# A graph network on one core: a finer count in stage 1, one instruction for three sums, and own sums moved ahead in the third layer

## What was changed

Three things change, in two stages.

1. Stage 1: the node number is split at 256 instead of 1024 (FINE). The low one-hot is 128 x 256 a tile. The high one-hot has 98 x 4 = 392 columns a tile (high part and the two bits between, FOLD = 4) and is now written for every group of four tiles (128 x 1568) instead of for every chunk (128 x 2744). PE runs four matmuls of 256 columns a tile, each with weights of its own (98 columns, every fourth element of `hoth`), where it ran two of 512 with the same weights. Two matmuls with zeros clear the PSUM banks first, since now no single matmul covers a whole bank.
2. Third layer, `first(j)`: the sum over the three tables is one `tensor_reduce` over 128 x 1428 elements with the table as the innermost axis (its elements lie 476 apart), into a tile `total` of its own.
3. Third layer, order, for all chunks but the last: `own_sums(c)`, the carry and `sum_with_carry` stand ahead of `second(j)`; `fill(c-1)` stands behind `second(j+1)`. PE's `turn` and `turn_back` stand inside job j's step, and jobs run on from j+1 to j+2 without a stop. ACT makes the mask `more` at the chunk's end. In the last chunk the own sums come behind `second(j+1)`.

The diff, with context cut:

```diff
@@ -28,6 +28,8 @@
...
 HIGH = NPAD // LOW
+FINE = 256
+FOLD = LOW // FINE
 HID1, HID2 = 64, 128
@@ -243,15 +245,16 @@
...
         wide_i = sb("wide_i", [P, LOW], i32)
-        wide = sb("wide", [P, LOW], f16)
+        wide = sb("wide", [P, FINE], f16)
         base_i = sb("base_i", [HIGH, LOW], i32)
...
         tri = sb("tri", [P, P])
-        hotl = sb("hot_low", [P, 2, GROUP, LOW], f16)
-        hoth = sb("hot_high", [P, 2, C, HIGH], f16)
+        hotl = sb("hot_low", [P, 2, GROUP, FINE], f16)
+        hoth = sb("hot_high", [P, 2, GROUP, HIGH, FOLD], f16)
+        none = sb("none", [P, 512], f16)
         pos = sb("pos", [P, NT])
@@ -273,7 +276,7 @@
...
         w = g.norm
-        highs = w.bank[:, Norm.USED:Norm.USED + HIGH]
+        highs = w.bank[:, Norm.USED:Norm.USED + HIGH * FOLD]

@@ -352,15 +355,12 @@
...
         def _(dve):
-            def hot_high(c):
-                if c > 1:
-                    dve.wait_ge(hots_used, (c - 1) * (C // GROUP))
-                nc.vector.tensor_tensor(hoth[:, c % 2], bc_feat(part[:, 1, c * C:(c + 1) * C], HIGH),
-                                        bc_tile(highs, C), ALU.is_equal)
-
-            def hot_low(n):
+            def hot(n):
                 if n > 1:
                     dve.wait_ge(hots_used, n - 1)
+                nc.vector.tensor_tensor(hoth[:, n % 2].rearrange("p t h k -> p t (h k)"),
+                                        bc_feat(part[:, 1, n * GROUP:(n + 1) * GROUP], HIGH * FOLD), bc_tile(highs, GROUP),
+                                        ALU.is_equal)
                 for j in range(GROUP):
@@ -402,26 +402,25 @@
...
             nc.vector.memset(ones[:], 1.0)
+            nc.vector.memset(none[:], 0.0)
             nc.vector.memset(xp[:], 0.0)
...
             dve.wait_ge(made, 1)
-            nc.vector.tensor_copy(wide[:], wide_i[:])
-            nc.vector.tensor_copy(highs, wide_i[:, 0:HIGH])
+            nc.vector.tensor_copy(wide[:], wide_i[:, 0:FINE])
+            nc.vector.tensor_copy(highs, wide_i[:, 0:HIGH * FOLD])
             nc.vector.tensor_copy(base[:], base_i[:])
...
             dve.wait_ge(win_here, 48)
-            nc.vector.tensor_scalar(part_i[:, 0, :], dwin[:, 1, :], LOW - 1, None, ALU.bitwise_and)
-            nc.vector.tensor_scalar(part_i[:, 1, :], dwin[:, 1, :], LOW.bit_length() - 1, None, ALU.logical_shift_right)
+            nc.vector.tensor_scalar(part_i[:, 0, :], dwin[:, 1, :], FINE - 1, None, ALU.bitwise_and)
+            nc.vector.tensor_scalar(part_i[:, 1, :], dwin[:, 1, :], FINE.bit_length() - 1, None, ALU.logical_shift_right)
             dve.drain()
...
             for n in range(GROUPS):
-                if n % (C // GROUP) == 0:
-                    hot_high(n // (C // GROUP))
-                hot_low(n)
+                hot(n)
                 if n == C // GROUP:
@@ -496,13 +495,15 @@
...
             last.then_inc(watt_done, 1)
+            for half in range(2):
+                nc.tensor.matmul(pcnt[0:HIGH, half * 512:(half + 1) * 512], none[:, 0:HIGH], none[:], start=True, stop=False)
             for n in range(GROUPS):
...
                     t = n * GROUP + j
-                    for half in range(2):
-                        last = nc.tensor.matmul(pcnt[0:HIGH, half * 512:(half + 1) * 512], hoth[:, (t // C) % 2, t % C, :],
-                                                hotl[:, n % 2, j, half * 512:(half + 1) * 512], start=(t == 0), stop=(t == ET - 1))
+                    for k in range(FOLD):
+                        last = nc.tensor.matmul(pcnt[0:HIGH, k * FINE:(k + 1) * FINE], hoth[:, n % 2, j, :, k], hotl[:, n % 2, j, :],
+                                                start=False, stop=(t == ET - 1 and k % 2 == 1))
                 last.then_inc(hots_used, 1)
@@ -1498,6 +1499,7 @@
...
         x2, radn, sums = sb("x2", [P, 2, C, F]), sb("radial", [P, 2, C, CON]), sb("sums", [P, 2, R, C, CW])
+        total = sb("total", [P, C, CW])
         deg, comb, tsb = sb("deg", [P, C]), sb("combined", [P, C, F]), sb("T", [P, 2, W])
@@ -1558,10 +1560,8 @@
...
                 dve.wait_ge(here[b], landed(j))
-                total = sums[:, b, 0]
-                for i in range(1, R):
-                    nc.vector.tensor_tensor(total, total, sums[:, b, i], ALU.add)
-                    dve.drain()
+                nc.vector.tensor_reduce(flat(total), sums[:, b].rearrange("p r t w -> p (t w) r"), AX.X, ALU.add)
+                dve.drain()
                 if kind == "e":
@@ -1614,18 +1614,25 @@
...
                 j = 3 * c
-                second(j)
-                if c:
+                late = c + 1 == EC
+                if late:
+                    second(j)
                     fill(c - 1)
+                    second(j + 1)
                 own_sums(c)
...
                 sum_with_carry(nc, dve, g, cr.pc, run[:], c, own[:])
+                if not late:
+                    second(j)
                 first(j + 2)
-                for i in (j + 1, j + 2):
-                    if i + 2 < J:
-                        first(i + 2)
-                    second(i)
+                if not late:
+                    first(j + 3)
+                    second(j + 1)
+                    if c:
+                        fill(c - 1)
+                    first(j + 4)
+                second(j + 2)
                 dve.drain()
@@ -1661,6 +1668,11 @@
...

+            def mask_after(c):
+                if c:
+                    act.wait_ge(filled, c)
+                nc.scalar.copy(more[:], bc_tile(g.more0[:, part(c)], F)).then_inc(more_set, 1)
+
             for j in range(2):
@@ -1672,14 +1684,17 @@
...
                 hidden(j + 1, range(2, 8))
+                if c + 1 < EC:
+                    hidden(j + 2, range(2))
                 out(j + 1)
-                if c:
-                    act.wait_ge(filled, c)
-                nc.scalar.copy(more[:], bc_tile(g.more0[:, part(c)], F)).then_inc(more_set, 1)
-                hidden(j + 2, range(8))
+                if c + 1 == EC:
+                    mask_after(c)
+                hidden(j + 2, range(2 if c + 1 < EC else 0, 8))
                 if j + 3 < J:
...
                 out(j + 2)
+                if c + 1 < EC:
+                    mask_after(c)

@@ -1700,24 +1715,32 @@
...

-            def step(j, more=True):
+            def step(j, more=True, carry=None):
                 hidden(j, range(2, 6))
...
                 hidden(j, range(6, 8))
+                if carry is not None:
+                    cr.turn(pe, carry, run[:, :, C - 1])
                 if more:
...
                 out(j, 1).then_inc(out_done, 1)
+                if carry is not None:
+                    cr.turn_back(pe, carry)

...
                 j = 3 * c
-                step(j)
-                step(j + 1, more=False)
-                cr.turn(pe, c, run[:, :, C - 1])
-                cr.turn_back(pe, c)
-                hidden(j + 2, range(2))
+                if c + 1 < EC:
+                    step(j, carry=c)
+                    step(j + 1)
+                else:
+                    step(j)
+                    step(j + 1, more=False)
+                    cr.turn(pe, c, run[:, :, C - 1])
+                    cr.turn_back(pe, c)
+                    hidden(j + 2, range(2))
                 step(j + 2, more=j + 3 < J)
...
             pe.wait_ge(hid_sb, 8 * J)
```

## The program it belongs to

```python
h = jnp.maximum(_layernorm(x, axis=-1), 0.0)      # before each layer
radial, conical = h[:, :16], h[:, 16:32]
rows = concatenate([src, dst]); cols = concatenate([dst, src])
neighbor_sum = segment_sum(conical[cols], rows, num_segments=100000)
deg = clip(segment_sum(ones_like(rows), rows, num_segments=100000), 1.0)[:, None]
combined = concatenate([radial, neighbor_sum / deg], axis=1)
out = relu(combined @ W1 + b1) @ W2 + b2          # 32 -> 128 -> 32
x = x + out
```

## Baseline

| | us |
|---|---|
| median of 3 runs | 4597.8 (4596.64 to 4600.95) |
| the profiled execution, its own time | 4597.06 |
| its span | 4595.2 |
| POOL busy | 3408.0 |
| DVE busy | 2919.1 |
| PE busy | 2312.3 |
| ACT busy | 951.4 |
| stage 1 (first gather to the next stage's first gathers) | 5.4 to 533.9 |
| third layer (first gather in it to the next stage's first) | 2984.9 to 3540.1 |

### Profiler output for the unedited kernel

How to read it: one execution, slowest core, us unless ns; L and a number is a source line. 1 busy time by engine, 2 the same in 40 slices (tenths; PEclk the granted TensorE clock), 3 DMA queues, 4 the chain that set the end, 5 groups by cost and what they waited for, 6 DMA issues and landing times. The chain is left out here.

```text
span 4595.2 us, 31284 instructions
## 1 busy us (share of the span) xinstructions
PE 2312.3 (50%) x8870; PEld 1409.5 (31%) x8870; DVE 2919.1 (64%) x3922; ACT 951.4 (21%) x1485; POOL 3408.0 (74%) x3151
## 2 busy tenths in 40 slices
PE   7820067775687740000433332067775567667763
PEld 3410044443455520000433332022222334434432
DVE  8876177775888856666311111067775799999995
ACT  0012022221455521111000000044443111111110
POOL 7777677774777747776688888777773777777776
PEclk9965555555899975555655555588887777777776
DMA  1035344442354432222122222255553111111110
GB/s 30 12 96 160 58 96 99 98 101 61 120 175 169 154 114 69 67 67 66 14 5 5 5 5 5 9 163 162 162 165 99 29 30 29 28 32 28 28 32 9
DMA packets 348973, 327.85 MB, mean 71 GB/s; under 512 B 223275, under 2 KB 295862, under 8 KB 347596
## 3 DMA queue, kind: packets, MB, share of 16 engines
q1 hardware_dynamic: 81568, 230.25, 14.0%
q0 software_dynamic: 144256, 45.62, 10.5%
q10 hardware_dynamic: 122976, 49.99, 4.7%
HBM read 170.38 MB, written 156.58 MB: 71 GB/s over the span
## 5 line engine op out<-in xcount | busy, mean ns | idle before, releaser
L547 POOL DMA_INDIRECT ring<-x_table,pos x784 | 777.7, 992 | 346.5 <-issue 243.1
L1415 POOL DMA_INDIRECT sum_table<-e_add_rows,e_add_idx x392 | 612.5, 1563 | 119.5 <-issue 118.9
L547 POOL DMA_INDIRECT ring<-con_table,pos x392 | 418.0, 1066 | 153.2 <-issue 121.6
L1967 PE MATMUL g_pX<-w,g_h_T 128*128 128x512 f32 x784 | 445.4, 720 | 157.8 <-DVEq L1821 157.8
L1785 POOL DMA_INDIRECT out_x<-g_out_rows,end_index x392 | 413.3, 1054 | 122.5 <-issue 119.2
L547 POOL DMA_INDIRECT ring<-g_table,pos x392 | 378.3, 965 | 168.9 <-issue 124.1
L547 POOL DMA_INDIRECT ring<-h_table,src x392 | 405.1, 1033 | 129.8 <-issue 123.8
L344 POOL DMA_INDIRECT x_dst<-in_x,dst x392 | 399.5, 1019 | 129.7 <-issue 129.7
L1693 PE MATMUL f_pH<-f_T,w2in 128*128 128x448 f32 x672 | 300.6, 594 | 255.6 <-DVE f_T L1581 255.6
L1467 PE MATMUL e_pS<-e_values,e_equal 128*128 128x18 f32 x784 | 167.9, 377 | 386.4 <-DVEq L1441 386.4
L165 ACT ACTIVATE norm_sq<-norm_xc 128x896 f32<-128x896 f32 x168 | 157.2, 949 | 890.6 <-DVE norm_xc L138 720.6
(11 more groups left out here) (343 smaller groups left out, 5033.2 us busy)
## 6 DMA issues: line engine op xcount, KB each, us to landing
f_sums<-sum_table ACTq DMA_DIRECT2D x126, 238.0 KB
sum_table<-c_zero SPq DMA_DIRECT2D x39, 715.0 KB
g_table<-c_g SPq DMA_DIRECT2D x42, 448.0 KB, 2.8
h_table<-a_xp SPq DMA_DIRECT2D x28, 560.0 KB, 3.5
a_x<-in_x SPq DMA_DIRECT2D x28, 448.0 KB, 5.8
b_h_node<-h_table ACTq DMA_DIRECT2D x28, 448.0 KB, 5.0
b_x_node<-in_x SPq DMA_DIRECT2D x28, 448.0 KB, 5.0
x_table<-b_x_node SPq DMA_DIRECT2D x28, 448.0 KB, 2.5
```

What stands on the lines that cost most here:

```text
L547: pool.indirect_dma_start(out=ring[:, t, :], out_offset=None, in_=table, in_offset=bass.IndirectOffsetOnAxis(ap=idx[:, c * C + t:c * C + t ...
L1415: pool.indirect_dma_start(out=g.sums[b], out_offset=bass.IndirectOffsetOnAxis(ap=aidx[:, c % 2, t:t + 1], axis=0), in_=add[:, c % 2, t, :] ...
L1967: last = nc.tensor.matmul(pX[d % 2][:, j * 512:(j + 1) * 512], tsb[:, 0, quad], g.w3[:, (2 * d + j) % 4, :], start=True, stop=True)
```

## Measured

Run time went down by 1.0%.

| | before | after |
|---|---|---|
| median, us | 4597.22 (4596.22 to 4600.95) | 4549.64 (4544.12 to 4554.56) |
| ratio | | 0.9895, interval [0.9878, 0.9912] |
| profiled execution, us | 4597.06 | 4544.8 |
| span | 4595.2 | 4542.9 |
| stage 1, first gather of the next stage | 533.92 | 507.49 |

The kernel got 48 us faster by the medians and 52 by the two profiled executions. The forecast was 4559.0. The mechanisms were the forecast ones, and both gains were forecast too small: in the profiled executions stage 1 won 26.4 where 20 were forecast, the third layer 22.4 where 18 were. The other stages, whose code is unchanged, gave 3.4 more. Of all runs in this study one was slow, the tenth of the order alone (4809.24 us at a mean granted clock of 0.555, where the other nine had 0.682 to 0.686).

A forecast was written before the change was run, and what follows sets the result against it. POOL was taken to bound stage 1, and DVE and PE taking turns the third layer, with POOL close behind; 4597.06 - 20 (stage 1) - 18 (third layer) = 4559 us, own range 4545 to 4575.

The forecast's parts named there:

- Its waits for PE should go.: Stage 1's count: DVE's waiting for PE, 27.4 us before, was to vanish, so the count takes 262 us.
- the cover: Stage 1: the count's chain ends at 484, POOL at 514, so 30 us are spare after POOL's gain.
- Rival B: Stage 1: loads and matmuls don't overlap, PE bounds the count, kernel 4657; chance 0.10, milder half-overlap form 4578, 0.04.
- a gather is held 0.10 x 0.8 / 2.5 = 0.03; about 215 gathers fall in the count, 7 us: Stage 1: holding of POOL's gathers that short low one-hots still cause, leaving POOL a gain of 27 - 7 = 20 us.
- upper bound of the text (27): Stage 1: POOL's gain is 27 us if no gather is held by a low one-hot any more.
- Its lower bound, 12: Stage 1: POOL's gain is 12 us if a short one-hot holds 0.2 whenever one of two gathers meets it.
- Rival D: Stage 1: a short one-hot catches gathers again and again, so only the third layer's 18 are left, 4579; chance 0.05.
- beside POOL: Third layer: the reduce's extra 0.8 us of DVE work a chunk runs alongside POOL's time, which bounds the layer.
- 9 us less: Third layer: POOL's held time of 47 us falls by 9 (bounds: 17 less, 10 more), so POOL ends at 3473.
- the forecast's other 9: Third layer's end: the last chunk's own sums start 7 to 8 us behind the last landing, where it was 16.
- Rival A: Third layer: POOL is held 10 us more, or the reduce costs 3.1; layer gains about 0, time 4577; chance 0.17.
- rival C: Both stages gain more: nothing held in stage 1 (27) and 27 in the third layer, 4543; chance 0.06.

The follow-up runs named there:

- the repeat: The changed kernel measured once more, unaltered: 4552.99 us, ratio 0.9895 against the kernel before; its profiled execution took 4555.19 us.

## Afterwards

### Why the prediction came out as it did

**What bounds the two stages.** Right for both. Stage 1 was POOL's: `hot_low` gone, POOL's time fell by 25.5 us and the end of the stage with it, though the count got longer. The third layer was that of DVE and PE taking turns, with POOL close behind: both experiments that cure one alone show it (order alone 8.6 us, reduce alone a loss).

**Part 1, DVE.** The new `hot_high` was forecast at 1.71 and took 1.775, a `hot_low` at 0.20 and took 0.20, the group at 2.5 and took 2.48. The count ended at 287.75, 14 us behind the forecast 274 or so, and 10.5 of them come from one step that failed: "Its waits for PE should go." They fell from 26.0 to 10.5 only. The chain behind it took 5 us more as well (DVE's wait for `in_x` loads rose from 61.7 to 67.1). So the last store went out at 498.4, and the cover was 5.6 us instead of 30. That it cost nothing was luck: a chain 6 us longer would have ended the stage.

**Part 1, PE.** Forecast 0.131 a pair and 2.1 us a group; measured 0.111 and 2.00. Rival B needed 0.19 to 0.24 a pair and is out. The rule of the Trainium skill that stood for it ("TensorE: Matmul & The Clock Gate", section "The mechanism": a load overlaps a matmul only when the row group differs) doesn't agree with this trace; the same section also allows a load ahead of a matmul when it goes to the background weight buffer, and that the trace doesn't contradict. A load and a matmul of 256 columns, on the same rows of the array, pass in 0.111 us, which is the time of the matmul's columns alone (half of the 0.21 for 512).

**Part 1, POOL.** The mechanism was right; the term "a gather is held 0.10 x 0.8 / 2.5 = 0.03; about 215 gathers fall in the count, 7 us" was mis-sized: 0.9 us was measured, 3.9 with twice the one-hots. It took a short one-hot's hold as half of its length, as it is at 1024 columns. So stage 1 gave 26.4, near the upper bound of the text (27), and 25 on average over the traces. Its lower bound, 12, doesn't come out of its own words (one of two gathers of a group held 0.2 is 20, which leaves 7), and nothing rested on it. Rival D, a gather caught by every group, is out: POOL was held 0.9 in step with the groups and 3.9 out of step.

**Part 2, the reduce.** Forecast 1.70, measured 1.78, and "beside POOL" only from the seventh chunk on. Run alone it was on the path and cost more than it saved.

**Part 3, the order.** The added wait was forecast at 2.5 us a chunk and took 2.6; a chunk without POOL's bound was forecast at some 33 and took 33.5 to 35.1. PE's wait for `f_T`, which was to go, stayed at 3.9 us a chunk. The wait for rows came, but later than "from the third or fourth chunk on": chunks of 39 and 40 begin with the seventh. The term that was mis-sized is again the held time. The text took 9 us less; it fell from 46.4 to 30.5, 16 less:

| DVE instruction beside the gather | before | after |
|---|---|---|
| scan of `fill` | 16.2 | 17.1 |
| adds over tables, 2 x 128x476 | 9.0 | gone |
| adds into x | 8.8 | 7.1 |
| scan of the own sums | 6.5 | 3.3 |
| `own_sum` add | 6.2 | 2.3 |

The adds went, as forecast, with 9.0 us by this count where the text had 12. What should have come back ("a gather that no longer meets an add may meet one of the scans") didn't, but for 0.9 on the fill's scan; the three others fell too. From the layer's first gather to its last one's end POOL needs 482.3 us instead of 497.5, 15.2 less where 9 were forecast. The last copy came 9.7 us behind that end instead of 18.3, 8.6 less, which is the forecast's other 9; the last stretch was 46.6, where the text had 41 plus a few. Behind the last copy 1.5 us were given back: 15.2 + 8.6 - 1.5 = 22.3. Rival A (10 us more held) is out; of rival C the stage's part came and not the layer's.

**The rest.** The stages between the two and the last one were to carry the gains through unchanged. They gave 3.4: 1.0, 3.0, 1.1 and 0.2 in the four before the third layer, and 1.9 lost in the last stage. The first three go with the finer count: together they gave 2.3 to 5.1 us in the nine traces in which it stands with one-hots written once, 0.9 with one-hots written twice, and -0.4 and -0.7 in the two traces with the old count. Why is open. The last stage took 1055.1 us before and 1055.4 to 1060.6 in all other traces, so its loss says little.

In all: 20 + 18 = 38 were forecast, 26.4 + 22.4 + 3.4 = 52.2 found in the profiled executions, and 47.6 by the medians. Of the 14 us between 38 and 52.2, 6.4 lie in stage 1, 4.4 in the third layer (POOL 6.2 more, less 0.4 and 1.5 behind it) and 3.4 in the rest. POOL's held time, which the text left too large in both terms, is the largest part. The profiled execution of the changed kernel was among its fastest: the repeat's trace, 10 us longer, gives 22.8 and 18.8 for the two stages, nearer to the forecast.

### What to carry to other kernels

Where GpSimd's gathers bound a stage, ask of every vector instruction beside them which operands it has and how long it is: long ones with two SBUF operands (scans, adds) hold a gather until they end, and cutting the scans gave 12 us here though it made DVE's work longer. Two parts of a change that cure two bounds of one stage must be judged together: alone, in one trace each, the order took 8.6 us off the layer and the reduce added 15.9, and with each other they took off 22.4. A cover worked out as "the other chain ends at X" should be told with the waits that it assumes gone: here 24 of its 30 us were not there. And before the gain of a stage is told to a few us, a second trace of the same kernel should be read: here two stages differed by 3.6 and 3.7 us between two traces.

### What the runs showed of the hardware that was not expected

- **Which vector work holds a gather.** In stage 1 and the third layer, gathers beside instructions with one operand in PSUM (`hot_high`), a reduce or a transpose took 0.94. Those beside a scan, an add of two SBUF operands, or the f16 one-hot of 1024 columns were held toward the instruction's end, 1.42 us in the row shown (2.36 against 0.94). Copies from SBUF to SBUF hold too: in the changed kernel's third layer those of L1571 held 7 of the 13 gathers that met them, 0.8 us in all. The Trainium skill ("SBUF — State Buffer", section "🔬 SBUF: two separate sides") says that DVE and GpSimd share one pair of ports, which a DVE operation in a mode that uses two ports, or one with two SBUF inputs beside a GpSimd operation that reads SBUF, holds for its whole length. The long instructions here agree. The short one-hots don't show it in full: at most 0.03 us held on average, of 0.29 long.
- **Splitting a scan.** A scan of 896 elements takes 2.02 us, four of 224 together 2.17, for 13.2 us less held by it in the layer (17.1 to 3.9).
- **PE pairs.** Weight loads of 98 columns hide wholly behind matmuls of 256 columns with the same rows, 0.111 us a pair.
- **Stops of POOL.** In all 13 traces POOL stops at the same three gathers of stage 1, for 3.1 to 8.4 us, and in 11 of them at the same two of the third layer, for 1.5 to 5.3, with nothing waited for (in the other two it waits for DVE at or near them). Two longer ones (4.0 and 3.2 us more) are most of the 10 us between the two profiled executions of the changed kernel.
